# Beta split into three bf16 parts and broadcast by one bf16 matmul, one product per half of the state, and first squares and gates loaded inside the scan

**Profile.** The page is one execution under the profiler, slowest core; times in us unless marked ns, Lnnn a source line. Parts: engine busy times, 40 slices in busy tenths (PEclk is TensorE's granted clock), DMA queues, the critical chain, the costliest instruction groups (busy, mean ns, idle before and its releaser), DMA issues. The chain is left out here.

```text
span 1791.2 us, 42010 instructions
## 1 busy us (share of the span) xinstructions
PE 1629.5 (91%) x13554; PEld 1072.1 (60%) x13554; DVE 1385.0 (77%) x2476; ACT 836.5 (47%) x1490; POOL 1209.9 (68%) x1123
## 2 busy tenths in 40 slices
PE   7999999749999999999999999999999997597774
PEld 5666666426666666666666666666666664465773
DVE  4565655248999999999999999999999996376654
ACT  2555554414444444444444444444444443365667
POOL 6544440038888888888888888888888885562530
PEclk9999999859999999999999999999999998799998
DMA  3232323355546544554555454456545541430008
GB/s 126 60 90 72 91 70 90 76 115 108 93 109 115 99 99 102 120 100 107 114 104 98 110 111 98 107 109 120 95 110 114 89 103 37 129 96 24 1 1 211
DMA packets 176542, 171.07 MB, mean 96 GB/s; under 512 B 61557, under 2 KB 160368, under 8 KB 166788
## 3 DMA queue, kind: packets, MB, share of 16 engines
q1 hardware_dynamic: 168340, 165.71, 41.5%
q10 hardware_dynamic: 2928, 2.25, 0.6%
q0 software_dynamic: 5120, 1.05, 0.6%
HBM read 139.74 MB, written 44.02 MB: 103 GB/s over the span
## 5 line engine op out<-in xcount | busy, mean ns | idle before, releaser
L780 POOL TENSOR_TENSOR keep<-S,route 128x512 f32<-128x512 f32 x576 | 606.7, 1075 | 0.0
L776 POOL TENSOR_TENSOR decayed<-S,brep 128x512 f32<-128x512 f32 x288 | 375.1, 1302 | 175.4 <-DVE S L940 150.8
L871 PEld LDWEIGHTS ps<-delta,KV 16*128 16x128 f32 x4608 | 302.8, 186 | 263.5 <-DVE delta L928 181.8
L805 ACT ACTIVATE ps<-ps 128x512 f32<-128x512 f32 x288 | 167.6, 582 | 604.7 <-PE ps L871 604.7
L871 PE MATMUL ps<-delta,KV 16*128 16x128 f32 x4608 | 412.8, 297 | 23.8 <-ACT ps L801 4.2
L934 DVE TENSOR_TENSOR ps<-ps,route 128x512 f32<-128x512 f32 x576 | 399.9, 694 | 23.8 <-ACT ps L805 15.2
L940 DVE TENSOR_TENSOR S<-ps,keep 128x1024 f32<-128x1024 f32 x288 | 352.7, 1225 | 26.0
L855 PE MATMUL ps<-KV,consts_sb 128*128 128x512 f32 x576 | 296.9, 597 | 9.3 <-DVE zero L965 9.3
L924 DVE TENSOR_TENSOR ps<-ps,S 128x512 f32<-128x512 f32 x288 | 202.7, 704 | 57.3 <-DVE S L940 49.8
L859 PE MATMUL ps<-zero 128*128 128x512 bf16 x576 | 222.6, 386 | 0.0
L281 POOL DMA_INDIRECT xcat<-emb_dram,rel_g x128 | 127.7, 998 | 120.9 <-DVE xcat L307 80.8
(11 more groups left out here) (175 smaller groups left out, 1666.6 us busy)
## 6 DMA issues: line engine op xcount, KB each, us to landing
brep<-beta_dram SPq DMA_DIRECT2D x280, 256.0 KB, 4.9
kvb_dram<-opb SPq DMA_DIRECT2D x144, 96.0 KB
route<-route_dram SPq DMA_DIRECT2D x72, 128.0 KB, 2.8
out_dram<-held SPq DMA_DIRECT2D x36, 256.0 KB, 3.2
keyT_dram<-kT SPq DMA_DIRECT2D x18, 256.0 KB, 2.4
beta_dram<-kvb_dram SPq DMA_DIRECT2D x18, 256.0 KB
KV<-kvb_dram SPq DMA_DIRECT2D x288, 16.0 KB
KV<-kvb_dram SPq DMA_DIRECT2D x36, 128.0 KB
```

The costliest lines, as they stand in the source:

```text
L776: nc.gpsimd.tensor_tensor(decayed[:, X], S[:, at(1, X)], brep[:, (r // 2) % 2, r % 2, X * UNIT:(X + 1) * UNIT], ALU.mult).then_inc(decayed ...
L780: nc.gpsimd.tensor_tensor(grouped(keep[:, at(a, X)]), grouped(S[:, at(a, X)]), weight(r, 1, a, X), ALU.mult).then_inc(keep_ready, 1)
L805: nc.scalar.activation(NEW[1][X], ARG[1][X], ACT.Tanh).then_inc(tanh_ready, 1)
L871: mm = nc.tensor.matmul(ARG[a][X][:, u * P:(u + 1) * P], KV[32 * c:32 * c + 16, r // TG, r % TG, 2 * X + m, :], delta[32 * c:32 * c + 16, ...
```

**Old kernel.**

- time, median of 3: 1791.27 us (1790.7 to 1792.24)
- the profiled execution's own time: 1793.11 us
- its span: 1791.2 us
- TensorE busy: 1629.5 us (91%)
- VectorE busy: 1385.0 us (77%)
- GpSimd busy: 1209.9 us (68%)
- ScalarE busy: 836.5 us (47%)
- stretch 600 to 1000 us, all scan: TensorE, VectorE, GpSimd busy: 392.96, 367.24, 347.90 us

**Computes.**

```python
kv = xf @ W_kv.T;  beta = sigmoid(xf @ W_beta.T + b_beta);  q = xf @ W_q.T
def step(S, inp):                      # 144 steps, one after the other
    kn = k_t / (norm(k_t) + 1e-6)
    retrieved = einsum('bnij,bnj->bni', S, kn)
    delta = v_t - retrieved
    outer = delta[..., :, None] * kn[..., None, :]
    S_upd = tanh(beta_t[..., None] * S + outer)
    S_new = (1.0 - w) * S + w * S_upd  # w: routing weight of the block, 0 for two of four
    Sq = einsum('bnij,bj->bni', S_new, q_t)
    block_out = Sq * (Sq * sigmoid(Sq))
    out_t = einsum('bn,bnd->bd', sm, block_out)
```

**Modification.** Beta of unit 0 is written as the sum of three bf16 numbers: in the first block VectorE rounds beta to bf16, subtracts, rounds the rest, and subtracts again. The parts go to DRAM, and come back in the scan as 96 rows (8 steps x 3 parts x 4 blocks) of bf16. One bf16 matmul with a 0/1 matrix picks the 12 rows of a step, adds the parts and spreads them over the partitions. It replaces the f32 matmul with the beta rows of KV. The products with w on VectorE, and those with 1 - w on GpSimd, become one instruction of 1024 columns per half instead of two of 512; the residual of the other half, which stood between VectorE's two, now stands ahead of the one. The order of the weights in the route tile changes with it: a matmul with a permutation takes the place of a transpose. The first two groups' squares and gates are loaded at the end of the scan's block instead of in the block behind it; there the expert weights are loaded after, and not before, the first loads.

```diff
@@ the first block, SyncE
+            def store_parts(sp, n, u):
+                sp.wait_ge(parts_ready, n + 2)
+                for j in range(NT):
+                    for tp in range(2):
+                        sp.dma_start(parts_d[ds(n * TG + (2 * j + tp), 1)].rearrange("o q b f -> b (o q) f"),
+                                     parts[B * tp:B * tp + B, u, j]).then_inc(parts_stored[u], 16)
...
                             compact(sp, i * 2 + u, u)
+                            store_parts(sp, i * 2 + u, u)
+                    store_parts(sp, NG - 2, 0)
@@ the first block, VectorE
+                    def split_beta(n, u, value):
+                        dve.wait_ge(opb_ready, n + 1 + PRIMED)
+                        dve.wait_ge(parts_stored[u], value)
+                        beta = opb[:, u, :, BO:BO + P]
+                        nc.vector.tensor_copy(parts[:, u, :, 0], beta).then_inc(parts_step, 1)
+                        dve.wait_ge(parts_step, n * 3 + 5)
+                        nc.vector.tensor_tensor(beta_in[:], beta, parts[:, u, :, 0], ALU.subtract).then_inc(parts_step, 1)
+                        dve.wait_ge(parts_step, n * 3 + 6)
+                        nc.vector.tensor_copy(parts[:, u, :, 1], beta_in[:]).then_inc(parts_step, 1)
+                        dve.wait_ge(parts_step, n * 3 + 7)
+                        nc.vector.tensor_tensor(parts[:, u, :, 2], beta_in[:], parts[:, u, :, 1],
+                                                ALU.subtract).then_inc(parts_ready, 1)
...
                             text_evacuate(n, 2)
                             text_evacuate(n, 3)
+                        before = 1 - u % 2
+                        split_beta(n - 1, before,
+                                   n * (PARTS_STORES // 2) + (PARTS_AHEAD + PRIMED - (1 + before) * (PARTS_STORES // 2)))
                         dve.wait_ge(sg_ready, n + 1)
                         dve.wait_ge(p2_ps, n + PRIMED)
                         nc.vector.tensor_tensor(xpT, P1_PS, sg, ALU.mult).then_inc(xpT_ready, 1)
...
+                    split_beta(NG - 1, 1, (NG - 2) * (PARTS_STORES // 2) + PARTS_AHEAD + PRIMED)
@@ the routing block, SyncE
                     compact(sp, NG - 1, 1)
+                    store_parts(sp, NG - 1, 1)
@@ the scan, SyncE
+                    def load_beta_parts(b, v):
+                        sp.dma_start(
+                            KB[0:PART_ROWS, v],
+                            parts_d[ds(b * TG, TG)].rearrange("t q b f -> (t q) (b f)").rearrange(
+                                "r (g w) -> (r g) w", g=NB)[:, 0:SLOTS // 2 * P]).then_inc(ops_in[v], 16)
...
                                     load_value_rows(sp, b + 1, 1 - v)
+                                    load_beta_parts(b + 1, 1 - v)
...
                     load_seen(T // TG - 1)
+                    for u in range(2):
+                        load_gated(sp, u, u)
                     store_gate(T // TG - 1)
@@ the scan, GpSimd
-                        for a in (1, 0):
-                            nc.gpsimd.tensor_tensor(grouped(keep[:, at(a, X)]), grouped(S[:, at(a, X)]),
-                                                    weight(r, 1, a, X), ALU.mult).then_inc(keep_ready, 1)
+                        nc.gpsimd.tensor_tensor(grouped(keep[:, of_half(X)]), grouped(S[:, of_half(X)]),
+                                                weight(r, 1, X), ALU.mult).then_inc(keep_ready, 1)
@@ the scan, TensorE
-                        nc.tensor.matmul(BETA, spread_b[X], KV[:, r // TG, r % TG].rearrange("p x f -> p (x f)"),
+                        nc.tensor.matmul(BETA, pick_step[0:PART_ROWS, r % TG], KB[0:PART_ROWS, r // TG, X * UNIT:X * UNIT + UNIT],
                                          start=True, stop=True).then_inc(beta_ps, 1)
@@ the scan, VectorE
-                    def scaled(t, r, a, X):
-                        dve.wait_ge(tanh_ready, t * 4 + (2 * X + (1 if a else 2) + PRIMED))
-                        nc.vector.tensor_tensor(grouped(NEW[a][X]), grouped(NEW[a][X]), weight(r, 0, a, X),
+                    def scaled(t, r, X):
+                        dve.wait_ge(tanh_ready, t * 4 + (2 * X + 2 + PRIMED))
+                        nc.vector.tensor_tensor(grouped(new_half(X)), grouped(new_half(X)), weight(r, 0, X),
                                                 ALU.mult).then_inc(scaled_ready, 1)
...
                     def half(t, r, X, other, last):
-                        scaled(t, r, 1, X)
                         residual(other[0], r + (1 if X else 0), 1 - X)
-                        scaled(t, r, 0, X)
+                        scaled(t, r, X)
                         new_state(t, X)
                         if not last:
                             decay(other[0] + (1 - X), X)
@@ the block behind the scan, SyncE
-                    for g in range(2):
-                        load(g, g)
                     sp.wait_ge(flushed[0], 64 * (T // 8 + 1) + PRIMED)
                     sp.dma_start(last_sq[:], sq_d[:, T, :]).then_inc(last_in, 16)
+                    for u in range(2):
+                        sp.wait_ge(z_ready, u + 1 + PRIMED)
+                        load_gated(sp, 2 + u, u)
                     sp.wait_ge(last_ready, 2)
                     sp.dma_start(gate_d[:, T, :], last_gate[:]).then_inc(last_out, 16)
+                    for dst, src in ((wd_sb, w_down), (wu_sb, w_up), (gw_sb, gate_w), (iota_sb, iota8),
+                                     (upb_sb, up_b), (downb_sb, down_b)):
+                        sp.dma_start(dst[:], src).then_inc(gate_in, 16)
```

More of the change, by code:

```diff
@@ L27 @@
 U32 = mybir.dt.uint32
+BF16 = mybir.dt.bfloat16
 ds = bass.ds
@@ L31 @@
 PRIMED = 1
+PARTS_AHEAD = 128
 def early_fusion_kernel(nc, patches, wtok, idx, embs, wtxt, w_in, w_proj, b_beta, w_out,
-                        gate_w, w_down, w_up, up_b, down_b, iota8, consts, out):
+                        gate_w, w_down, w_up, up_b, down_b, iota8, consts, pick, out):
     IG, _, FK, GT = patches.shape
@@ L66, in early_fusion_kernel @@
     kvb_d = nc.dram_tensor("kvb_dram", [UA, T, SLOTS // 2, 3 * P], F32).ap()
+    parts_d = nc.dram_tensor("parts_dram", [T, 3, B, P], BF16).ap()
     beta_d = nc.dram_tensor("beta_dram", [UA, T, SLOTS // 2, P], F32).ap()
@@ L91, in early_fusion_kernel @@
             "p2_read_act", "kn_ready", "kqT_read", "tanh_ready", "xt_ps", "xt_read", "sum_ready", "z_ready",
-            "opb_stored0", "opb_stored1", "kqT_stored0", "kqT_stored1", "sq_out0", "sq_out1")}
+            "opb_stored0", "opb_stored1", "parts_stored0", "parts_stored1", "kqT_stored0", "kqT_stored1", "sq_out0", "sq_out1")}
         with nc.Block() as block:
@@ L97, in _ @@
                     sp.sem_inc(s, PRIMED)
+                for u in range(2):
+                    sp.sem_inc(primed[f"parts_stored{u}"], PARTS_AHEAD)
         turns_dve, turns_pool = sem("turns_dve"), sem("turns_pool")
@@ L103, in early_fusion_kernel, with load_gated @@
         wout_sb, wout_in = sb(whole, "wout_sb", [P, D]), sem("wout_in")
+        sq = early[:, 0:2 * UNIT].rearrange("p (u j f) -> p u j f", u=2, j=NT)
+        gate = sb(whole, "gate", [P, 2, NT, P])
+        sq_in = [sem(f"sq_in{u}") for u in range(2)]
+        def load_gated(sp, g, u):
+            for tp in range(2):
+                for dst, src in ((sq, sq_d), (gate, gate_d)):
+                    sp.dma_start(dst[B * tp:B * tp + B, u],
+                                 src[:, ds(g * TG + 1, TG), :].rearrange("b (j tp) f -> tp b j f", tp=2)[tp]
+                                 ).then_inc(sq_in[u], 16)
         scan = whole.enter_context(ExitStack())
-        consts_sb, consts_in = sb(scan, "consts_sb", [P, 4, P]), sem("consts_in")
-        spread_v, spread_b, mask = consts_sb[:, 0, :], [consts_sb[:, 1 + X, :] for X in range(2)], consts_sb[:, 3, :]
+        consts_sb, consts_in = sb(scan, "consts_sb", [P, 3, P]), sem("consts_in")
+        spread_v, mask, by_place = (consts_sb[:, k, :] for k in range(3))
         KV = sb(scan, "KV", [P, 2, TG, XM, P])
@@ L115, in key_columns @@
             return held[:, at:at + 31 * KT_COL + 1:KT_COL]
+        parts_stored = [primed[f"parts_stored{u}"] for u in range(2)]
         kv_clear, kt_clear, zero_filled = sem("kv_clear"), sem("kt_clear"), sem("zero_filled")
         ops_in = [sem(f"ops_in{v}") for v in range(2)]
-        OPS_PER_BATCH = 16 * 28
+        OPS_PER_BATCH = 16 * 27
+        PART_ROWS = TG * 3 * NB
         def load_key_columns(sp, b, v):
@@ L140, in load_value_rows @@
                              ).then_inc(ops_in[v], 16)
[L141 to L144, removed]
         with ExitStack() as ctx:
@@ L166, in early_fusion_kernel @@
             beta_in = sb(ctx, "beta_in", [P, NT, P])
+            parts = wtok_sb[:].rearrange("p k d -> p (k d)").bitcast(BF16).rearrange(
+                "p (u j q f) -> p u j q f", u=2, j=NT, q=3)
             ksq = sb(ctx, "ksq", [P, NT, P])
@@ L175, in early_fusion_kernel @@
             mx = sb(ctx, "mx", [P, TILES])
```

(84 more changed lines are left out.)

4 lines of the change are left out of this document (2 added, 2 removed).

**Outcome.** New time over old: 1.021, so slower.

The kernel took 1828.78 us (1825.79 to 1832.92, 4 runs) against 1791.7 us (1790.7 to 1792.24) before, on the same chip: a ratio of 1.021, 95% interval 1.0198 to 1.0223. The forecast was 1779 us, faster. The profiled execution took 1831.0 us, its span 1829.3 us.

The account below looks back on a forecast made before the run. The prediction took VectorE to bound the scan's half step and balanced three stretches: 1791 - 37 (scan) + 27 (groups in front) + 6 (way to the scan) - 10 (behind) = 1777 us. It said 1779 us, range 1757 to 1804.

Parts of the forecast that it names:

- The scan: In the scan, 288 half steps of 3.87 us each lose 0.13 us: 37 us less.
- What set the half: In the scan, VectorE sets the half step; merging its two products makes 1.39 us into about 1.23.
- The rival that didn't come: In the scan, the residual waits for retrieval about 0.1 us every half, scan gives only 9 us: 1805 us; slower 0.27.
- The groups in front: Before the scan, four new VectorE operations ahead of the gating product cost 1.4 to 2.0 us in 16 groups: 27 us.
- The way to the scan: Between the first block and the scan, extra stores and the last split delay the change by some 6 us.
- Behind the scan: After the scan, gates loaded earlier let GpSimd start about 7 us sooner, next groups following closer: 10 us less.

**Why the prediction was wrong.**

**The main cause.** The change shortened a half of the scan, one update of one half of the state, from 3.87 to 3.69 us, some 52 us in 287 halves, and lost that and more in two places, one that the forecast had not seen and one that it had counted, at 27 us for 33.0. First, VectorE's loop over 32 halves came to lie in its program so that the branch back to its beginning waits for instructions: seven gaps of 3.5 to 4.3 us, with a lower TensorE clock behind them. With 60 instructions on VectorE ahead of the scan that only count up a semaphore nobody waits for, and nothing else altered, the gaps vanish, and the kernel takes 1788.57 us instead of 1828.78; the same 60 instructions in the old kernel bring seven gaps into it and make it 1820.2 us. Second, VectorE's split of beta into three parts stands ahead of the gating product, which TensorE waits for: with the split moved behind it, and nothing else, the kernel takes 1793.86 us. Either loss, 40 or 35 us, is about as large as the whole slowdown of 37 us; with both undone, and a start that waited 9 us too long put right, the changed kernel takes 1749.76 us, 2.4% less than before.

The forecast was a sum: 37 us off the scan, 27 more in the groups in front, 6 more on the way to the scan and 10 off behind it, from 1791 to 1777 us (it said 1779). Measured were 7.5 off, 33.0 and 16.2 more and 12.7 off, and 9.2 more at the start.

**The scan: 37 us off were forecast, 7.5 came.** The step that failed is that 288 times the gain of one half is the gain of the scan: what a turn of VectorE's loop costs was put at nothing. The gaps and the slower halves behind them cost 41.9 us, as with the 60 instructions the scan takes 1066.7 us, 49.4 less than the 1116.1 before. One half gained even more than forecast, 0.18 us against 0.13, but that was luck: most of it did not come from where the forecast had it. No row of the old trace shows the gaps, because the old loop lay well; nothing of the change's arithmetic predicts them.

**What set the half.** The forecast had VectorE as the limit and gave one product of 1024 columns in place of two of 512 all the gain, 1.39 us busy against 1.23; it called TensorE as full, but counted nothing for its shorter broadcast. With two products put back and the short broadcast kept (and no gaps), a half takes 3.74 us: the merged product is worth 0.05 us, since the two had overlapped their neighbours, and the other 0.13 came with the bf16 broadcast and GpSimd's merged product. VectorE showed almost no idle time before, yet its first product began only when the tanh behind TensorE's outer product was done, 0.73 us after the start of the decay (beta times S) where 0.61 was possible. The trace before puts this on TensorE's two passes of the broadcast and not on GpSimd: an outer product started 0.63 us after GpSimd's share of it lay in PSUM, right behind TensorE's own earlier work. No run put GpSimd's two products back alone.

**The rival that didn't come.** It was feared that the residual (values less the retrieved ones), no longer behind a product, would wait 0.1 us for retrieval in every half, for 1805 us. It doesn't: it starts 0.61 us after the decay's start, overlapped with it. In 900 us of scan the residuals wait 11.0 us for retrieval, all in the slow halves behind the gaps; without the gaps no such wait is left. That the kernel came out slower is not this rival's doing.

**The groups in front: 27 us forecast, 33.0 came.** The mechanism was right, and so was the price: the four operations took 0.41, 0.69, 0.43 and 0.69 us, TensorE's wait rose from at most 0.5 to 1.69 us, and a group cost 1.6 us more on the average, 27 us in 17 groups. Missed were some 6 us in two groups: 4.1 in one, where the first cast took 2.84 us beside a GpSimd memset and the projection behind it 7.60 us for 5.91, and 1.7 in the next, whose projection took 7.60 us too.

**The start: 9.2 us, not forecast.** A memset for the split of a group that doesn't exist waits for the last image patch's product, ahead of the first normalisation. With it put behind that normalisation the first projection starts at 36.87 us again. That run as a whole was slower, 1852.58 us: in it a new wait of about 0.34 us arose in every pass of the scan's loop, and the scan took 20.1 us more. Its VectorE program is one instruction shorter; whether that is the cause is not shown.

**The way to the scan: 6 us forecast, 16.2 came.** SyncE's queue issues sixteen stores of parts in 11.59 us ahead of the loads that the first block ends with, and eight more in 6.17 us in the routing block. The way takes 70.8 to 72.5 us in all six kernels with these stores and 56.2 and 59.0 us in the two without. That the stores cause it is read from the traces; no run took them away or moved them.

**Behind the scan: 10 us forecast, 12.7 came.** GpSimd starts 9.3 us sooner after the last state write, as its gates are loaded by then.

**What to carry to other kernels.**

A loop on an engine has a place in its program, and a change anywhere ahead of it moves it: look for a gap of "issue" at the first instruction of a pass and at the packet count of the instruction queue before you credit or blame the arithmetic, and try some idle instructions where the engine waits anyway. New work on an engine that is 56% busy, as VectorE was in front of the scan, is not free and not costly by itself: put it behind the instruction that the busy engine waits for, not ahead. An engine without idle time may still be led by another, where two of its instructions overlap less than they could.

**What the runs showed of the hardware.**

- A loop of VectorE that branches back cost 3.5 to 4.3 us (after) or 2.4 to 2.65 us (the old kernel with 60 idle instructions) of idling at a turn, or none, by its place alone; 36 or 35 more packets on the instruction queue go with seven such turns.
- TensorE, 38% busy during such a gap, was granted 0.53 on the average in the 11 us behind it and 1.00 before and afterwards; sixteen matmuls of retrieval took 1.10 us for 0.69.
- An f32 to bf16 cast of 512 columns on VectorE took 0.36 to 0.43 us, and 2.84 us in the one case of the kernel after where GpSimd's memset ran beside it.
- In the run with the memset moved, whose VectorE program was one instruction shorter, the scan took 20.1 us more; the cause is not shown.
